# First mixer's attention in a fused graph network layer pair: the divisors of the linear attention taken per node and head, and spread by ScalarE and TensorE, in place of four wide reciprocals on VectorE

## The chip, the cores and the metric

The kernel runs on one core of a Trainium2 chip. A core has four engines that matter here: TensorE (PE in the profile, with PEld for its weight loads), VectorE (DVE), ScalarE (ACT) and GpSimd (POOL), and queues for transfers, among them that of SyncE (SP). The metric is the device time of one execution in microseconds (us). TensorE runs at one of two clock levels, 1.2 or 2.4 GHz; the profile gives the granted clock as a share of the full one.

## The reference, cut to what matters

The whole program is two graph layers over 625 nodes of 256 features: a relational convolution, a linear-attention mixer with a small feed-forward part, an 8-expert and a 64-expert block, and a second convolution and mixer. The change concerns the attention of the first mixer only:

```python
q = (x @ Wq + bq).reshape(B, L, 8, 32)
k = (x @ Wk + bk).reshape(B, L, 8, 32)
v = (x @ Wv + bv).reshape(B, L, 8, 32)
q_phi, k_phi = phi(q), phi(k)            # x + 1 where x > 0, else exp(x)
kv = einsum('blhd,blhe->bhde', k_phi, v)
k_sum = k_phi.sum(axis=1)
z = 1.0 / (einsum('blhd,bhd->blh', q_phi, k_sum) + 1e-06)
out = einsum('blhd,bhde,blh->blhe', q_phi, kv, z)
out = out.reshape(B, L, 256) @ Wo + bo
x = layernorm(x + out, ln1_g, ln1_b)
```

Here B is 1 and L is 625. z has one value for each node and head, 625 x 8.

## The kernel before, in words

The 625 nodes are 5 tiles of 125 (TP = 125, NT = 5); the 256 features are 2 chunks of 128 (KD = 2), each with 4 heads of 32. Feature-major tensors such as `qphi` and `xT2` have the 128 features of a chunk on the partitions and the nodes along the row. A feature-major product is made in two halves of 313 columns (HN), one per PSUM bank, in banks 6 and 7.

The attention isn't a stage of its own. The first part of the program builds adjacency sums from the 20,625 edges in 55 groups (EG). For each group VectorE makes three one-hot tables and a weighted window (L2059 and tensor operations), ScalarE spreads the coefficients for the window (`expand`, L1618), TensorE multiplies (`window_sums`, 15 pairs of small matmuls, L1049 and L1051), and VectorE adds the result into the adjacency table two groups later (the flush, recorded on L1783, the line of the helper `tt`). The mixer is cut into pieces that are hung between the groups by hand: each engine has a list `order` of (slot, piece). TensorE runs a piece of slot k behind the matmuls of group k. ScalarE runs it behind the expansion for group k+2. VectorE runs it in the round that flushes group k and prepares group k+2. Engines are in order, so whatever stands behind a piece that waits has to wait too. Between the pieces, VectorE loads the window's start into a register ahead of each flush (L2066).

The pieces around the change: `key_value_sums` makes `kvbd` and `ksbd`, block-diagonal 128x128 tables per chunk, of the key-value products and of the key sums. `attend(i)` has chunk j = i // 2 and half hf = i % 2: TensorE multiplies `ksbd` (L960) and `kvbd` (L961) with the half of `qphi`. So the divisor of a head appears 32 times over, once for each feature. VectorE then adds 1e-6 (L1980), takes the reciprocal of the 128x313 (L1981), multiplies into `xT2` (L1982) and waits for its own product. `attended(t)` is the product with `wo` per node tile (L968) and two additions. `norm_sums` (L1818) starts the layer norm, and `project(q)` (L1008) are the first large products of the relational convolution. TensorE's project(0) needs four attended tiles, and project(1) all five. The slots are:

| piece | slots before |
|---|---|
| key_value_sums | 13 (VectorE 14) |
| attend 0 to 3 | 15, 16, 17, 18 |
| attended 0 to 4 | 19 to 23 |
| norm_sums (VectorE) | 24 |
| project(0), project(1) | 25 |

Each semaphore counts: `m_mm` the products of TensorE for the mixer, `m_out` what VectorE has taken out, `m_pre` and `m_exp` the hand-over to ScalarE for the exponentials.

## Time and profile before

| what | value |
|---|---|
| time, median of 3 runs | 896.24 us (894.99 to 896.62) |
| the profiled execution | 898.02 us, its span 896.4 us |
| TensorE busy | 724.3 us (81%) |
| VectorE busy | 474.1 us (53%) |
| ScalarE busy | 164.5 us (18%) |
| mean granted clock of TensorE | 0.928 |

The span is the time from the first to the last instruction of the profiled execution. Busy shares are means over stages that have different limits; the edge groups with the mixer's pieces fill about the first third of the span. The clock is 1.00 at 2.4 GHz and 0.50 at 1.2 GHz, and a value in between is a mean over the stretch.

### The profile page before, as it was taken

To read this page: it belongs to the slowest core of one execution; us is meant where nothing else is said; L and a number is where in the kernel's file an instruction comes from. 1 tells how busy PE (TensorE), PEld (TensorE's weight loads), DVE (VectorE), ACT (ScalarE), POOL (GpSimd) and SP (SyncE) were. 2 spreads that over 40 slices of the span, in tenths; PEclk is the share of its full clock that TensorE was granted. 3 is DMA by queue.
4 is the path that set the end of the run, shared out by engine and by line. 5 is a ranking of instruction groups with operands and counts; after the bars stand their busy time and mean duration, and the time that the engine had idled before them with its cause. 6 is when DMAs were issued, how large, how long until landed. Compare 5 with 4: busy or idle time off the path is not lost.

```text
span 896.4 us, 13765 instructions
## 1 busy us (share of the span) xinstructions
PE 724.3 (81%) x5065; PEld 518.2 (58%) x5075; DVE 474.1 (53%) x1110; ACT 164.5 (18%) x366; POOL 224.1 (25%) x237
## 2 busy tenths in 40 slices
PE   2456767898999967999997788876868899998881
PEld 1345556787788745899964556643424455554440
DVE  7535888856657574311116256688677733333223
ACT  0310221222421001433311021121200012221110
POOL 4000000000000001333310777777120134444310
PEclk9997988899999975999999899998898999999996
DMA  3450110000000016799927256666409489999962
GB/s 108 91 172 1 37 59 1 1 1 1 1 2 2 2 58 230 232 315 322 322 84 263 85 140 186 173 175 162 128 18 407 134 290 402 402 403 402 405 269 88
DMA packets 82273, 147.32 MB, mean 164 GB/s; under 512 B 10413, under 2 KB 54989, under 8 KB 82195
## 3 DMA queue, kind: packets, MB, share of 16 engines
q1 hardware_dynamic: 67622, 115.08, 36.3%
q0 software_dynamic: 11408, 28.34, 11.0%
q10 hardware_dynamic: 3165, 2.88, 0.9%
q8 instruction: 46, 0.75, 0.3%
q14 instruction: 32, 0.26, 0.1%
HBM read 128.25 MB, written 21.47 MB: 167 GB/s over the span
## 4 chain that ended last, share of the span: by engine, by line
PE 53%; DVE 20%; DMA 11%; issue 3%; SPq 1%; DVEq 1%; ACT 1%; POOL 1%; POOLq 0%; ACTq 0%
PE ps L1225 6%; PE ps L1239 5%; PE ps L1023 5%; PE ps L1386 5%; DMA arena<-in_L_ffn_W_dram 5%; PE ps L1518 4%; PE ps L897 4%; PE ps L1049 4%; PE ps L1541 4%; DVE arena L1783 4%; DVE arena L2568 2%; DMA rows<-in_L_ffn_W_dram 2%; PE ps L1008 2%; PE ps L996 2%; PE ps L1051 2%
## 5 line engine op out<-in xcount | busy, mean ns | idle before, releaser
L735 POOL DMA_INDIRECT big<-xn_rows,spots x46 | 45.4, 987 | 413.0 <-DVE spots L2193 327.7
L1049 PE MATMUL ps<-big 125*128 125x144 bf16 x825 | 91.7, 238 | 14.6 <-issue 7.7
L1783 DVE TENSOR_TENSOR arena<-arena,ps 125x400 f32 x110 | 58.0, 527 | 79.9 <-PE ps L1051 63.9
L1049 PEld LDWEIGHTS ps<-big 125*128 125x128 bf16 x825 | 82.6, 105 | 20.0 <-issue 9.2
L1051 PE MATMUL ps<-big 125*128 125x64 bf16 x825 | 89.6, 202 | 0.0
L1051 PEld LDWEIGHTS ps<-big 125*128 125x128 bf16 x825 | 80.5, 103 | 6.9 <-issue 4.2
L1783 DVE TENSOR_TENSOR big<-ps,b1cols 128x512 f32<-128x512 f32 x32 | 22.1, 692 | 107.4 <-PE ps L1527 107.4
L2568 DVE TENSOR_TENSOR_SCAN arena<-arena,ps 128x512 f32<-128x512 bf16 (+1 forms) x41 | 51.6, 1258 | 41.0 <-PE ps L1404 31.8
L1386 PE MATMUL ps<-arena,kept 125*128 125x512 bf16 (+1 forms) x225 | 56.7, 411 | 17.3 <-DVE arena L2568 15.9
L799 POOL DMA_INDIRECT mixw<-btab,srcs x56 | 55.6, 993 | 48.1 <-DMA btab<-yb 31.3
L853 PE MATMUL ps<-zerob 128*128 128x512 bf16 x257 | 65.2, 405 | 1.6 <-DVE big L2324 0.8
L2059 DVE TENSOR_SCALAR big<-iota,srcf 125x640 bf16<-125x640 f16 x165 | 58.1, 381 | 0.0
L1225 PE MATMUL ps<-big,arena 128*128 128x128 f32 x448 | 54.4, 281 | 2.6 <-issue 1.4
L1225 PEld LDWEIGHTS ps<-big,arena 128*128 128x128 f32 x448 | 54.0, 198 | 3.8 <-issue 3.2
L740 POOL DMA_INDIRECT ys<-big,goes x32 | 32.6, 1018 | 89.5 <-ACT big L1758 87.0
L1618 ACT COPY picks<-big 125x624 bf16<-125x624 bf16 x55 | 38.0, 709 | 84.3 <-DVE big L1783 83.9
L799 POOL DMA_INDIRECT kept<-btab,srcs x48 | 49.0, 1022 | 14.9 <-issue 14.3
L1518 PE MATMUL ps<-arena,big 128*64 128x512 f32 x192 | 46.5, 605 | 7.5 <-DMA arena<-in_L_ffn_W_dram 7.3
L1239 PE MATMUL ps<-arena,big 128*128 128x256 f32 x224 | 50.7, 380 | 0.0
L1386 PEld LDWEIGHTS ps<-arena,kept 125*128 125x128 bf16 x225 | 22.5, 107 | 47.9 <-DVE arena L2568 18.5
L1541 PE MATMUL ps<-arena,big 128*64 128x256 f32 x384 | 45.6, 379 | 1.3 <-issue 1.3
L853 PEld LDWEIGHTS ps<-zerob 128*128 128x128 bf16 x267 | 27.0, 103 | 32.6 <-issue 6.9
(388 smaller groups left out, 1196.5 us busy)
## 6 DMA issues: line engine op xcount, KB each, us to landing
arena<-in_L_ffn_W_dram SPq DMA_DIRECT2D x64, 1024.0 KB, 12.8
arena<-in_L_ffn_W_dram POOLq DMA_DIRECT2D x12, 1024.0 KB, 6.7
rtab<-arena SPq DMA_DIRECT2D x40, 256.0 KB, 3.7
arena<-new_node SPq DMA_DIRECT2D x40, 128.0 KB, 3.4
rows<-in_L_ffn_W_dram SPq DMA_DIRECT2D x4, 1024.0 KB
mixw<-in_L_ffn_W_dram SPq DMA_DIRECT2D x4, 1024.0 KB, 19.7
turned<-in_L_ffn_W_dram SPq DMA_DIRECT2D x4, 1024.0 KB, 19.6
kept<-in_L_ffn_W_dram SPq DMA_DIRECT2D x4, 1024.0 KB, 19.9
```

The source lines that it names most:

```text
L799: pool.indirect_dma_start(fetched[i][:, 4 * h + j, :], None, btab.ap(), bass.IndirectOffsetOnAxis(ap=srcs[:, c:c + 1].bitcast(U32), axis=0 ...
L853: pe.matmul(ps[:, bank, :], zerob[:, 0:128], zerob[:, :], start=True, stop=True)
L1049: pe.matmul(psflat[:, at:at + K2 * WIN], ohs[:, s, u, t * TP:t * TP + 128], pieces[:, 0:K2 * WIN], start=first and t % 2 == 0, stop=False, ...
L1051: m = pe.matmul(psflat[:, at + K1 * WIN:at + K2 * WIN], ohs[:, s, u, t * TP:t * TP + 128], pieces[:, K2 * WIN:KC * WIN], start=False, stop ...
L1225: m = pe.matmul(ps[:, 2 + 2 * (c % 2) + h, m_ * 128:(m_ + 1) * 128], fw1[:, c % 2, k, (4 * h + m_) * 128:(4 * h + m_ + 1) * 128], fxT[:, c ...
L1239: m = pe.matmul(ps[:, 6 + c % 2, 0:D], fh[:, c % 2, k, :], fw2[:, c % 2, k, :], start=(k == 0), stop=(k == 7))
L1386: m = pe.matmul(ps[:, 6 + b % 2, 0:n], split[:, t, k, :], onehot[:, i % 2, t, h * MB:h * MB + n], start=(k == 0 and t == 0), stop=(k == 2 ...
L1518: m = pe.matmul(ps[64 * e:64 * e + 64, 2 + s % 2, :], xeT[:, s % 2, k, 64 * e:64 * e + 64], ew[s % RING][0][:, e, k * H1:(k + 1) * H1], st ...
L1541: m = pe.matmul(ps[64 * e:64 * e + 64, 6 + s % 2, 0:D], hact[:, s % 2, k, 64 * e:64 * e + 64], ew[s % RING][1][:, e, k * D:(k + 1) * D], s ...
L1783: return v.tensor_tensor(out, p, q, op)
L2059: return v.tensor_scalar(ohs[:, s, u, :], iota16[0:EP, :], col, None, ALU.is_equal)
L2568: v.tensor_tensor_scan(runs[:, b % 2, 0:n], arep[:, b % 4, 0:n], ps[:, 6 + b % 2, 0:n], runs[:, (b - 1) % 2, MB - 1:MB] if b else -3e38, A ...
```

## The change

The divisors are now computed with the nodes on the partitions: `weight_sums` multiplies each node tile of `qphi` with four columns of the key sums, one per head, for both chunks, so that all divisors stand in one 125x40 piece of PSUM bank 6. `shares` on VectorE adds 1e-6 and takes the reciprocal there. `spread_shares` on ScalarE copies each value 32 times into `yb` (125x1280). `turn_shares(j)` on TensorE transposes the five tiles of a chunk, and `keep_shares(j)` on ScalarE copies them into `xT2`. The attend pieces multiply `kvbd` alone, and VectorE multiplies the result in place into `xT2`. The halves are now 375 and 250 columns (three and two tiles), in banks 6 and 7. Two attend pieces share a slot: weight_sums and shares are in slot 15, the turns and copies in 16 and 17, attend 0 and 1 in 18, attend 2 and 3 in 19. attended(t) moves one slot back, to 20 to 24, and its last one shares slot 24 with norm_sums. `ksbd` is now written in 4 of its 128 columns.

```diff
--- before.py
+++ after.py
@@ -318,6 +318,7 @@
                    kept2[:, 0:2048].rearrange("p (e n) -> p e n", e=2)])
         RING = len(ew)
 
+        share = tmpf[0:TP, 0:NT * KD * 4]
         lst = tmpf[:, 2 * D:2 * D + 6 * KD].rearrange("p (c n) -> p c n", c=KD)
         lmv = tmpf[:, 2 * D + 6 * KD:2 * D + 8 * KD].rearrange("p (c n) -> p c n", c=KD)
         lrs = tmpf[:, 2 * D + 8 * KD:2 * D + 9 * KD]
@@ -372,6 +373,7 @@
         tr_mm, tr_copied = sem("tr_mm"), sem("tr_copied")
         m_mm, m_out, m_pre, m_exp = sem("m_mm"), sem("m_out"), sem("m_pre"), sem("m_exp")
         m_relu = sem("m_relu")
+        weights_mm, shares_out = (m_pre, KD + NT), (m_exp, KD + NT)
         moe_w = [sem("moe_w0"), sem("moe_w1")]
         moe_used = sem("moe_used")
         moe_h, moe_act, moe_y, moe_acc = sem("moe_h"), sem("moe_act"), sem("moe_y"), sem("moe_acc")
@@ -483,6 +485,8 @@
                 most()
                 eng.nop()
 
+        HALVES = ((0, 3), (3, NT))
+
         def is_last(s):
 
             return isinstance(s, int) and s in (NFULL - 1, NBLK - 1)
@@ -954,11 +958,30 @@
                                       start=(t == 0), stop=(t == NT - 1))
                 product(m)
 
+            def weight_sums():
+                pe.wait_ge(m_out, 8)
+                for t in range(NT):
+                    for j in range(KD):
+                        at = (t * KD + j) * 4
+                        m = pe.matmul(ps[0:TP, 6, at:at + 4], qphi[:, j, t * TP:(t + 1) * TP], ksbd[:, j, 0:4],
+                                      start=True, stop=True)
+                m.then_inc(weights_mm[0], 1)
+
+            def turn_shares(j):
+                pe.wait_ge(shares_out[0], shares_out[1] + 1 + j)
+                for t in range(NT):
+                    bk, off = (6, t * TP) if t < 4 else (7, 0)
+                    m = pe.transpose(ps[:, bk, off:off + TP], yb[:, t, j * 128:(j + 1) * 128], ident[0:TP, 0:TP])
+                m.then_inc(weights_mm[0], 1)
+
             def attend(i):
                 j, hf = i // 2, i % 2
-                pe.wait_ge(m_out, 8 + i)
-                pe.matmul(ps[:, 6, 0:HN], ksbd[:, j, :], qphi[:, j, hf * HN:(hf + 1) * HN], start=True, stop=True)
-                product(pe.matmul(ps[:, 7, 0:HN], kvbd[:, j, :], qphi[:, j, hf * HN:(hf + 1) * HN],
+                t0, t1 = HALVES[hf]
+                if i < 2:
+                    pe.wait_ge(shares_out[0], shares_out[1] + 3)
+                else:
+                    pe.wait_ge(m_out, 8 + i - 1)
+                product(pe.matmul(ps[:, 6 + hf, 0:(t1 - t0) * TP], kvbd[:, j, :], qphi[:, j, t0 * TP:t1 * TP],
                                   start=True, stop=True))
 
             def attended(t):
@@ -1028,9 +1051,10 @@
             order = [(0, list_rows), (1, lambda: loop_product(0)), (2, lambda: loop_product(1)), (3, turn_vectors),
                      (4, lambda: queries(0)), (6, lambda: queries(1))]
             order += [(7 + t, lambda t=t: keys_values(t)) for t in range(NT)]
-            order += [(13, key_value_sums)]
-            order += [(15 + i, lambda i=i: attend(i)) for i in range(4)]
-            order += [(19 + t, lambda t=t: attended(t)) for t in range(NT)]
+            order += [(13, key_value_sums), (15, weight_sums)]
+            order += [(16 + j, lambda j=j: turn_shares(j)) for j in range(KD)]
+            order += [(18 + i // 2, lambda i=i: attend(i)) for i in range(4)]
+            order += [(20 + t, lambda t=t: attended(t)) for t in range(NT)]
             order += [(at, lambda q=q: project(q)) for q, at in enumerate(PROJECT_AT)]
             order += [(READY[0] + 1 + i // 3, lambda i=i: aggregate(0, i)) for i in range(NB0 * NT)]
             order += [(35, lambda: mixed_turn(0)), (36, lambda: mixed_turn(1))]
@@ -1599,6 +1623,16 @@
                 nc.scalar.activation(tmpr[:, (t % 2) * D:(t % 2 + 1) * D], tmpr[:, (t % 2) * D:(t % 2 + 1) * D],
                                      ACT.Exp).then_inc(m_exp, 1)
 
+            def spread_shares():
+                act.wait_ge(weights_mm[0], weights_mm[1] + 2)
+                nc.scalar.copy(yb[:, :, :].rearrange("p t (c f) -> p (t c) f", f=32),
+                               share[:, :].unsqueeze(2).to_broadcast([TP, NT * KD * 4, 32])).then_inc(shares_out[0], 1)
+
+            def keep_shares(j):
+                act.wait_ge(weights_mm[0], weights_mm[1] + 3 + j)
+                nc.scalar.copy(xT2[:, j, 0:4 * TP], ps[:, 6, 0:4 * TP])
+                nc.scalar.copy(xT2[:, j, 4 * TP:N], ps[:, 7, 0:TP]).then_inc(shares_out[0], 1)
+
             def keep_hidden_half(i):
                 act.wait_ge(m_mm, 18 + i)
                 c = VCOL["b1"] + i // 2
@@ -1621,6 +1655,8 @@
             order = [(5, lambda: query_exp(0)), (6, lambda: query_exp(1))]
             order += [(7 + t, lambda t=t: key_exp0(t)) for t in range(NT)]
             order += [(13, zero_results)]
+            order += [(15, spread_shares)]
+            order += [(16 + j, lambda j=j: keep_shares(j)) for j in range(KD)]
             order += [(at, lambda q=q: keep_projected(q)) for q, at in enumerate(PROJECT_AT)]
             order += [(25, lambda: sqrt_of(rstd[:, :], rstd[:, :], 2))]
             order += [(37 + i // 3, lambda i=i: keep_hidden_half(i)) for i in range(16)]
@@ -1967,19 +2003,24 @@
                     mark(tt(kvbd[:, j, :], ps[:, 6 + j, 0:128], headmask[:, :], ALU.mult))
                     mark(v.tensor_copy(scr[:, j:j + 1], ps[:, 6 + j, 128:129]))
                     step.wait()
-                    m = v.tensor_scalar(ksbd[:, j, :], headmask[:, :], scr[:, j:j + 1], None, ALU.mult)
+                    m = v.tensor_scalar(ksbd[:, j, 0:4], headmask[:, :].rearrange("p (h f) -> p h f", h=4)[:, :, 0],
+                                        scr[:, j:j + 1], None, ALU.mult)
                     if j == KD - 1:
                         m.then_inc(m_out, 1)
                     else:
                         mark(m)
 
+            def shares():
+                dve.wait_ge(weights_mm[0], weights_mm[1] + 1)
+                done(v.tensor_scalar(share[:, :], ps[0:TP, 6, 0:NT * KD * 4], 1e-6, None, ALU.add))
+                v.reciprocal(share[:, :], share[:, :]).then_inc(weights_mm[0], 1)
+
             def attend(i):
                 j, hf = i // 2, i % 2
                 dve.wait_ge(m_mm, 9 + i)
-                t3 = tmpf[:, hf * HN:(hf + 1) * HN]
-                done(v.tensor_scalar(t3, ps[:, 6, 0:HN], 1e-6, None, ALU.add))
-                done(v.reciprocal(t3, t3))
-                tt(xT2[:, j, hf * HN:(hf + 1) * HN], ps[:, 7, 0:HN], t3, ALU.mult).then_inc(m_out, 1)
+                t0, t1 = HALVES[hf]
+                part = xT2[:, j, t0 * TP:t1 * TP]
+                tt(part, ps[:, 6 + hf, 0:(t1 - t0) * TP], part, ALU.mult).then_inc(m_out, 1)
                 dve.wait_ge(m_out, 9 + i)
 
             def attended(t):
@@ -2029,9 +2070,9 @@
             order = [(0, edge_lists), (1, keep_rows_list), (2, lambda: add_loop(0)), (3, lambda: add_loop(1)),
                      (4, keep_vectors), (5, lambda: queries(0)), (6, lambda: queries(1))]
             order += [(7 + t, lambda t=t: keys_values(t)) for t in range(NT)]
-            order += [(14, key_value_sums)]
-            order += [(15 + i, lambda i=i: attend(i)) for i in range(4)]
-            order += [(19 + t, lambda t=t: attended(t)) for t in range(NT)]
+            order += [(14, key_value_sums), (15, shares)]
+            order += [(18 + i // 2, lambda i=i: attend(i)) for i in range(4)]
+            order += [(20 + t, lambda t=t: attended(t)) for t in range(NT)]
             order += [(24, lambda: norm_sums(17)), (25, lambda: normalised(ya, ya, last=False)),
                       (26, lambda: scale("ln1_g")), (27, first_shift), (34, lambda: add_part(0)), (35, lambda: mixed_turn(0)),
                       (36, lambda: mixed_turn(1)), (37, add_bias)]
```

## Rows read from the trace of the kernel before

**Rows 1.** The page: busy time, share of the span and instructions of each engine.
```profile
PE 724.3 (81%) x5065; PEld 518.2 (58%) x5075; DVE 474.1 (53%) x1110; ACT 164.5 (18%) x366; POOL 224.1 (25%) x237
```

**Rows 2.** The chain that ended last, 121 to 167 us, by line.
```profile
by line: DVE arena L1783 19.0%; DVE tmpf L1981 18.5%; DVE big L2059 17.4%; DVE big L1783 7.7%; DVEq L2066 7.6%; issue 6.0%; DVE ya L1783 5.8%; DVE turned L1783 4.3%; PE ps L1049 4.3%; DVE tmpf L1980 3.5%; PE ps L1051 1.8%; DVE weights L1783
```

**Rows 3.** Busy time by stretch: us, engines (instructions), granted clock, DMA.
```profile
121.40:166.60 45.20, 30.59 (x336) 25.64 (x337) 38.09 (x83) 5.68 (x8) 0.00 (x0) 0.81 0.02 8
166.60:216.20 49.60, 49.60 (x436) 43.73 (x434) 28.59 (x78) 14.37 (x33) 0.00 (x0) 0.96 0.01 1
```

**Rows 4.** VectorE's timeline: start, length, operation, idle before it.
```profile
122.32 0.57 DVE L1783 TENSOR_TENSOR arena<-arena,ps 125x400 f32 x1 [0.92 <-issue]
...
124.49 0.48 DVE L1980 TENSOR_SCALAR tmpf<-ps 128x313 f32<-128x313 f32 x1
125.00 2.12 DVE L1981 RECIPROCAL tmpf<-tmpf 128x313 f32<-128x313 f32 x1
127.15 0.48 DVE L1783 TENSOR_TENSOR turned<-ps,tmpf 128x313 f32<-128x313 f32 x1
128.84 0.57 DVE L1783 TENSOR_TENSOR arena<-arena,ps 125x400 f32 x1 [1.20 <-issue]
...
147.63 0.57 DVE L1783 TENSOR_TENSOR arena<-arena,ps 125x400 f32 x1 [0.85 <-DVE turned L1783]
```

**Rows 5.** TensorE's timeline: an attend piece and the first attended.
```profile
134.20 1.41 PE L960 MATMUL ps<-turned,ksbd 128*128 128x313 f32 x2 [3.82 <-DVE turned L1783]
...
146.93 2.04 PE L968 MATMUL ps<-mixw,turned 128*125 128x256 f32 x4 [3.87 <-DVE turned L1783]
```

**Rows 6.** Timeline, 164 to 172 us: TensorE and VectorE enter the projections.
```profile
164.03 0.30 PE L1049 MATMUL ps<-big 125*128 125x144 bf16 x1 [2.21 <-DVE big L1783]
...
165.18 0.57 DVE L1783 TENSOR_TENSOR arena<-arena,ps 125x400 f32 x1 [0.41 <-issue]
...
166.62 5.50 PE L1008 MATMUL ps<-arena,xnT 128*125 128x256 f32 x16
...
167.34 1.72 DVE L1818 BATCH_NORM_STATS2 stats<-ya 125x6 f32<-125x256 f32 x5
...
171.96 0.23 PE L1049 MATMUL ps<-big 125*128 125x144 bf16 x1
```

**Rows 7.** Timeline and groups: prices of the nearest operations.
```profile
693.09 2.40 PE L1103 MATMUL ps<-wr,xnT 128*125 128x64 f32 x20 [0.88 <-DVE xnT L1798]
...
112.39 4.06 PE L953 MATMUL ps<-big,kept 125*128 125x129 f32 x20
...
219.50 0.72 PE L978 MATMUL ps<-ident,ya 125*128 125x125 f32 x5 [1.89 <-DVE x L1783]
...
325.51 0.20 DVE L1783 TENSOR_TENSOR picks<-ps,rb 125x40 f32<-125x40 f32 x1 [0.89 <-PE ps L1103]
...
322.45 0.19 DVE L1806 RECIPROCAL rstd<-rstd 125x5 f32<-125x5 f32 x1
...
L1723 ACT COPY arena<-ps 128x512 f32<-128x512 f32 x40 | 23.2, 585 | 118.9 <-PE ps L1404 66.9 <-DMA rtab<-arena 52.0
...
137.33 0.71 ACT L1618 COPY picks<-big 125x624 bf16<-125x624 bf16 x1 [5.44 <-DVE big L1783]
```

**Rows 8.** Timeline: what starts behind TensorE, and one window at full clock.
```profile
172.16 0.37 ACT L1611 COPY kept<-ps 125x256 f32<-125x256 f32 x1 [1.10 <-PE ps L1008]
...
188.42 0.23 PE L1049 MATMUL ps<-big 125*128 125x144 bf16 x1
...
189.80 1.97 PE L1008 MATMUL ps<-arena,xnT 128*125 128x256 f32 x8
...
190.11 0.57 DVE L1783 TENSOR_TENSOR arena<-arena,ps 125x400 f32 x1 [1.61 <-PE ps L1051]
```

**Rows 9.** Busy time by stretch of 2 us: two slices with their clock.
```profile
168.00:170.00 2.00, 2.00 (x6) 1.57 (x5) 1.51 (x9) 0.00 (x0) 0.00 (x0) 0.50 0.00 0
...
218.00:220.00 2.00, 0.51 (x5) 1.00 0.00 0
```

## The prediction, made before the kernel was changed

> **What bounds the kernel now.** I read the page first, for the whole: TensorE is busy 81% of the span and VectorE 53%, so no engine is the limit everywhere [rows 1], and the change is worth what its own stage makes of it. The diff touches the pieces of slots 14 to 24 of the edge groups, so next I took the chain that ended last over the stretch that holds them. From 121 to 167 us its entries are nearly all VectorE, and the reciprocal (L1981) alone is 18.5% of it, 8.5 us [rows 2]. The stage table says the same by busy time: from 121.4 to 166.6 VectorE has 38.1 of 45.2 us and TensorE 30.6 at a granted clock of 0.81, with 336 matmuls; from 166.6 to 216.2 TensorE is busy all 49.6 us, VectorE 28.6 [rows 3]. So the attention stretch is paced by VectorE, and the reader is to see where that ends: at 166.62, when TensorE enters the projections (L1008) [rows 6].
>
> VectorE's own timeline shows one attend group: a body of flush, one-hots and weighting from 122.32 to 124.49 (2.17), then 0.51 for adding 1e-6, 2.15 for the reciprocal, 0.48 for the product, and the next flush at 128.84 [rows 4]. The four such groups last from 122.32 to 147.63, 25.3 us. The five groups with attended(t) last from 147.63 to 165.18, 17.55 us, or 3.45 each and 0.32 more for the one that builds the next window compare [rows 4, 6]. After one more body, the sums of the layer norm start at 167.34 [rows 6]. TensorE stood idle 3.8 us ahead of one attend and 3.9 ahead of the first attended [rows 5].
>
> **The change, step by step.** I replay the stage on the clock of the old trace. A window (30 small matmuls) takes 1.4 us at 2.4 GHz (188.42 to 189.80) and 2.6 at 1.2 GHz (164.03 to 166.62) [rows 6, 8]. VectorE starts 0.3 us after the matmul it waits for, ScalarE 0.2 after; I allow 0.1 back to TensorE [rows 6, 8].
>
> *Removed.* Four adds and four reciprocals of 313 columns, 4 x (0.51 + 2.15) = 10.6 us of VectorE, all on the path; and the wide sums on TensorE, two passes per attend, which lay partly under waits.
>
> *weight_sums.* 10 products of 4 columns are 20 passes with a full weight load each. The nearest rows: 20 passes of 64 columns in 2.40 us at the full clock, 20 of 129 columns in 4.06 with the clock mostly down [rows 7]. The clock fell just here in the old trace, so I take 3.65: 121.25 to 124.9. Window 16 queues behind it and ends at 127.0 (one part at each level).
>
> *shares.* VectorE's group 15 body ends at 124.3; it waits until 125.2. The add costs 0.20 (a 125x40 operation on PSUM). The reciprocal of 40 columns isn't in the trace: between 0.19 (5 columns) and 2.12 (313) lie 6.25 ns a column, so 0.41 [rows 4, 7]. Done at 125.85. The 0.4 us that a group costs between piece and flush is covered by the wait for window 16: flush 16 at 127.3, a wait of 1.45.
>
> *spread_shares.* ScalarE writes 125x1280. 256 columns took 0.37 and 512 took 0.585, so 0.83 ns a column and 1.22; by the bf16 copy with a spread operand (0.71 for 624) 1.46 [rows 7, 8]. I take 1.3: done 127.2. It lies beside window 16. Queued behind it is the expansion for the next group, 0.7 us, due only at 128.9.
>
> *turn_shares, keep_shares.* Five transposes took 0.72 [rows 7]. The two copies per half, 500 and 125 columns, are 0.8 together by the same slope. So: turn 0 from 127.25, window 17 to 129.35, copy 0 under it to 128.95, turn 1 to 130.05, window 18 to 131.45, copy 1 under it to 131.05. These copies are costed at nothing because a window covers each; uncovered, each costs VectorE 0.8. Groups 16 and 17 have no piece of VectorE now, so it runs bodies at the pace of the windows: flush 17 at 129.65, body to 131.8, flush 18 at once.
>
> *attend, two in a group.* Products of 375 and 250 columns need 1.2 us of TensorE together, and end at 132.7; window 19 to 134.1. VectorE's body 18 (with the window compare, 2.49) ends 134.3, its two in-place products (0.55 and 0.45 by the 313-column row) 135.35, and after waiting for its own product the next flush comes 0.85 later, 136.2 [rows 4]. Group 19 the same: flush 20 at 140.3.
>
> So groups 15 to 19 cost VectorE 18.0 us: five bodies 11.2, shares 0.6, four products 2.1, two gaps 1.7, three waits 2.5 (0.9 and 1.45 named above, 0.15 at window 17). The old four groups cost 25.3; the saving is 7.3, and the moved attended(t) pieces now start at 140.3 instead of 147.63. Four of them (14.1) bring flush 24 to 154.4; its body, the fifth attended and the norm's wait bring the norm sums to 157.5 instead of 167.34. **VectorE is 9.85 earlier**: 2.5 more than the 7.3, because the fifth attended now fills the group that had the norm alone and saves a gap and a body.
>
> *What TensorE makes of it.* Window 25 can start when body 23 ends, 153.1, window to 154.5, first projection to 156.3; the second needs the last attended, 157.5, and ends at 159.35. In the old trace the same two projections run from 166.62 to 171.96, 5.34 for 16 passes: 1.8 for the second at the full clock and 3.6 for the first at the lower one [rows 6]. That is 12.6 earlier, more than VectorE's 9.85, since the old kernel entered them with the lower clock from 164 on (granted 0.50 at 168 to 170) [rows 9]. If the clock falls at the same place again (window 2.6, first projection 3.6), they end at 161.2: 10.8 earlier. The dip followed an idle of 2.21 us [rows 6]; the new groups leave some 1.1 us idle each, so I weight the first more: **12.0**. Behind it, VectorE hands over body 25 at 163.1 and TensorE asks for it at 164.3, so TensorE sets the pace from there, and what follows moves as a whole. The weight loads of later layers start when compute frees their buffers, so they move too.
>
> The profiled execution was 898.02 us, its span 896.4, so this one should be 886.0. It was 1.8 above the median of the runs; from 896.24 the forecast is **884.2**.
>
> **A rule against it.** In the row of the stage table that holds five transposes the granted clock is 1.00, at 218 to 220 us with TensorE busy 0.51 of 2 us [rows 9]. The Trainium skill (TensorE: Matmul & The Clock Gate, Part 4: PE-mode transpose) states that transposes do not count as busy for the clock. This case's trace neither keeps nor breaks that, since other matmuls stood around them; by the rule, turn_shares would bring the lower clock, which is the second rival.
>
> **Rivals.**
> *Hand-overs in a row* (0.18). The values go VectorE, ScalarE, TensorE, ScalarE, TensorE, ScalarE, TensorE before the first product. If the windows don't cover the copies (2 x 0.8), the spread costs 1.46 and queues an expansion (0.7), and weight_sums needs 4.06, VectorE loses 2 to 4 us more; with the dip as before, the gain is 5 to 9.5, time 887 to 891. For it: six hand-overs. Against: ScalarE is busy 5.7 of 45.2 us [rows 3].
> *The lower clock throughout* (slower, 0.05). If TensorE stays at 1.2 GHz from 121 on, the stage becomes TensorE's: weight_sums 4.1, ten windows 26, turns 2.6 (twice the 0.72, with the hand-overs left bare), attends 5.6 and attended 10.2 (1.41 and 2.04 each, as those two groups took behind their idle times), projections 7.2 (twice 3.6), waits 1.5, together 57.2 [rows 5, 7]. From 121.25 that ends at 178.45, against 171.96: 6.5 slower, about 902.7. The full clock in all gives 12.6 the other way, so it decides from about two thirds of the stretch spent at 1.2 GHz. Against: the old stretch had 0.81 despite idles of 3.9 us, and this one is denser.
> *No gain at the end* (within 0.2%, 0.04): about two thirds at the lower clock, or the gain given back by dips later; 896.2. For a give-back nothing in the stages from 166.6 speaks.
> *More than 14* (0.07): the clock holds from 121 on, weight_sums 2.4, window 16 at 125.0, and attends a further 1.5 earlier; 880 to 882.
>
> **Chances and range.** The forecast case, a gain of 10 to 14, has 0.66. Faster by over 0.2% (1.8 us, about what a measurement of this kernel can tell from no change) has 0.91, within it 0.04, slower 0.05. The range takes the forecast case, part of the hand-overs and the edge of the high clock: 881 to 888.
>
> **What the new profile would show.** Reciprocal one row of 125x40 near 0.41 us; spread near 1.3; 20 passes of weight_sums in 2.4 to 4.1; VectorE waiting once for weight_sums and once for window 16 and not for ScalarE; flush 20 near 140 and norm sums near 157.5; TensorE's second projection done between 159 and 161, granted clock above 0.81 over the stretch; from there every stage as long as before. I would be wrong if ScalarE's copies end the waits of TensorE for over 1 us each, if the clock in the stretch is lower than 0.81, or if a stage behind 216 us grows.

## The result, and the profile after

The changed kernel takes 891.8 us (median of 7 runs, 888.89 to 894.01), the kernel before in the same measurement 896.62 us. The ratio on record is 0.9929 (95% interval 0.9907 to 0.995); the quotient of the two medians is 0.9946, which lies in the same interval. The kernel is faster by about 0.7%, but the forecast was 884.2 us in a range of 881 to 888, and the time is above that range. The profiled execution took 891.35 us, where 886.0 was expected; its span is 889.6. A second measurement gave 889.90 us against 898.19, a ratio of 0.9906 (0.9869 to 0.9943). One later run of `after_pad2` (1001.04 us) and one of the kernel before (1245.33 us) fell in a slower state, with a mean granted clock of 0.735 and 0.566, and are left out of what is compared below.

The page, first part, and the chain that ended last from 122 to 158 us, by line; they answer to [rows 1] and [rows 2]:

```profile
PE 725.7 (82%) x5097; PEld 518.4 (58%) x5097; DVE 464.4 (52%) x1104; ACT 166.7 (19%) x371; POOL 224.8 (25%) x237
```

```profile
by line: DVE arena L1819 20.6%; DVE big L2100 18.4%; PE ps L966 9.5%; PE ps L1073 8.5%; DVE ya L1819 8.3%; DVE big L1819 8.0%; issue 7.1%; DVEq L2107 5.3%; DVE turned L1819 5.0%; PE ps L1075 3.8%; PE ps L974 3.0%; DVE weights L1819 1.8%; DV
```

VectorE lost 9.7 us of busy time, and its reciprocal has gone from the chain. In its place stand weight_sums (L966) with 9.5% and the first turn (L974) with 3.0%. The next view gives busy time by stretch (us, engines with instructions, granted clock, DMA), to be held against [rows 3]:

```profile
122.20:155.30 33.10, 27.39 (x345) 24.48 (x345) 26.20 (x70) 9.37 (x15) 0.00 (x0) 0.90 0.03 12
155.30:204.90 49.60, 48.72 (x452) 43.07 (x450) 30.84 (x83) 14.27 (x33) 0.00 (x0) 1.00 0.00 1
```

The granted clock of the stage rose from 0.81 to 0.90, and a stretch of 49.6 us behind it, as long as the one in [rows 3], is at the full clock throughout, where it was 0.96 before. VectorE's timeline of the changed kernel (start, length, operation, idle before it), beside [rows 4] and [rows 6]:

```profile
123.05 0.57 DVE L1819 TENSOR_TENSOR arena<-arena,ps 125x400 f32 x1 [1.07 <-issue]
...
125.48 0.20 DVE L2015 TENSOR_SCALAR tmpf<-ps 125x40 f32<-125x40 f32 x1 [0.18 <-PE ps L966]
125.72 0.40 DVE L2016 RECIPROCAL tmpf<-tmpf 125x40 f32<-125x40 f32 x1
128.22 0.57 DVE L1819 TENSOR_TENSOR arena<-arena,ps 125x400 f32 x1 [2.10 <-PE ps L1075]
...
131.11 0.57 DVE L1819 TENSOR_TENSOR arena<-arena,ps 125x400 f32 x1 [0.64 <-PE ps L1075]
...
137.60 0.57 DVE L1819 TENSOR_TENSOR arena<-arena,ps 125x400 f32 x1 [0.85 <-DVE turned L1819]
...
141.61 0.57 DVE L1819 TENSOR_TENSOR arena<-arena,ps 125x400 f32 x1 [0.85 <-DVE turned L1819]
...
158.78 1.73 DVE L1854 BATCH_NORM_STATS2 stats<-ya 125x6 f32<-125x256 f32 x5
```

These are the flushes of groups 15, 16, 17, 19 and 20, with `shares` between the first two. VectorE waits twice in a place of its own, 0.18 us for weight_sums and 2.10 for window 16, then 0.64 for window 17. Nowhere does it wait for ScalarE. TensorE and ScalarE over the same groups, against the prices in [rows 7]:

```profile
122.04 3.41 PE L966 MATMUL ps<-ksbd,turned 128*125 128x4 f32 x20 [2.13 <-DVE ksbd L2006]
...
127.88 1.28 PE L974 MATMUL ps<-ident,yb 125*128 125x125 f32 x5
...
130.79 0.74 PE L974 MATMUL ps<-ident,yb 125*128 125x125 f32 x5
...
132.74 1.30 PE L984 MATMUL ps<-turned,kvbd 128*128 128x375 f32 x4
...
158.80 1.99 PE L1031 MATMUL ps<-arena,xnT 128*125 128x256 f32 x8 [0.88 <-DVE ya L1819]
...
160.90 0.23 PE L1073 MATMUL ps<-big 125*128 125x144 bf16 x1
```

```profile
126.15 1.26 ACT L1628 COPY yb<-tmpf 125x1280 f32<-125x1280 f32 x1 [9.58 <-DVE tmpf L2016]
...
129.20 0.57 ACT L1633 COPY turned<-ps 128x500 f32<-128x500 f32 x1 [1.17 <-PE ps L974]
129.67 0.27 ACT L1634 COPY turned<-ps 128x125 f32<-128x125 f32 x1
```

The second projection ends at 160.90, where it ended at 171.96 [rows 6], so it comes 11.1 us earlier in these two profiles. But the two spans differ by 6.8 us only. Part of the rest is before the stage. TensorE's timeline at its first window sums, and the first flush on VectorE, before:

```profile
37.31 0.30 PE L1049 MATMUL ps<-big 125*128 125x144 bf16 x1 [7.71 <-issue]
...
40.25 0.57 DVE L1783 TENSOR_TENSOR arena<-arena,ps 125x400 f32 x1 [7.24 <-PE ps L1051]
```

and the same two places after:

```profile
36.12 0.30 PE L1073 MATMUL ps<-big 125*128 125x144 bf16 x1 [6.53 <-issue]
...
39.62 0.23 PE L1075 MATMUL ps<-big 125*128 125x64 bf16 x1 [1.81 <-issue]
...
41.05 0.57 DVE L1819 TENSOR_TENSOR arena<-arena,ps 125x400 f32 x1 [8.04 <-PE ps L1075]
```

The changed kernel begins its windows 1.2 us earlier, but TensorE then stands still for 1.81 us in the middle of one ("issue": nothing that the profile shows releases it), and the first flush is 0.8 late. The other part is behind the stage. Stretches of 2 us in the same code, before and after:

```profile
305.00:307.00 2.00, 2.00 (x11) 1.75 (x10) 0.00 (x0) 0.00 (x0) 0.00 (x0) 1.00 0.05 12
```

```profile
294.00:296.00 2.00, 2.00 (x6) 1.59 (x5) 0.00 (x0) 0.00 (x0) 0.00 (x0) 0.50 0.01 4
```

At the lower clock 6 matmuls are done where 11 were. But this dip doesn't belong to the changed kernel: the kernel before has it at the same code in its three other profiles (from 303.0, 304.5 and 302.0 us), and the first, on which the forecast was made, is the only one without it. In its third profile:

```profile
304.00:306.00 2.00, 2.00 (x6) 1.67 (x7) 0.00 (x0) 0.00 (x0) 0.00 (x0) 0.63 0.04 12
```

At 686 us a run of useless products (`keep_running`, which holds TensorE busy while the expert lists are made) is hit as well in this profile, before and after:

```profile
695.54 5.13 PE L853 MATMUL ps<-zerob 128*128 128x512 bf16 x23
```

```profile
686.15 7.03 PE L857 MATMUL ps<-zerob 128*128 128x512 bf16 x24
```

In the second and third profile of the changed kernel this run takes 5.13 us, as before.

### The profile page after: what moved, and what is told of

Read it like the earlier page. It is cut to its first block, busy times and chain, and to the rows that moved or that the text cites. A ratio compares the mean times of both kernels' runs of the same rounds, so it can differ in the third digit from the quotient of the medians.

```text
span 889.6 us, 13820 instructions
## 1 busy us (share of the span) xinstructions
PE 725.7 (82%) x5097; PEld 518.4 (58%) x5097; DVE 464.4 (52%) x1104; ACT 166.7 (19%) x371; POOL 224.8 (25%) x237
## 4 chain that ended last, share of the span: by engine, by line
PE 56%; DVE 19%; DMA 9%; issue 3%; SPq 2%; POOL 1%; ACT 1%; DVEq 1%; POOLq 0%; ACTq 0%
PE ps L1249 6%; PE ps L1263 5%; PE ps L1046 5%; PE ps L1542 5%; PE ps L1410 5%; PE ps L1565 4%; PE ps L1073 4%; PE ps L901 4%; DVE arena L1819 3%; DVE arena L2609 3%; DMA rows<-in_L_ffn_W_dram 2%; DMA arena<-in_L_ffn_W_dram 2%; PE ps L1019 2%; PE ps L1075 2%; DVE ya L1819 2%
## 5 line engine op out<-in xcount | busy, mean ns | idle before, releaser
L1073 PEld LDWEIGHTS ps<-big 125*128 125x128 bf16 x825 | 81.6, 104 | 17.9 <-DVE big L1819 8.7
L1075 PEld LDWEIGHTS ps<-big 125*128 125x128 bf16 x825 | 79.7, 103 | 7.8 <-issue 4.9
L857 PE MATMUL ps<-zerob 128*128 128x512 bf16 x267 | 68.5, 412 | 0.9 <-DVE big L2365 0.9
L803 POOL DMA_INDIRECT kept<-btab,srcs x48 | 49.8, 1037 | 14.6 <-issue 14.3
```

The source lines that it names most:

```text
L803: pool.indirect_dma_start(fetched[i][:, 4 * h + j, :], None, btab.ap(), bass.IndirectOffsetOnAxis(ap=srcs[:, c:c + 1].bitcast(U32), axis=0 ...
L857: pe.matmul(ps[:, bank, :], zerob[:, 0:128], zerob[:, :], start=True, stop=True)
L1073: pe.matmul(psflat[:, at:at + K2 * WIN], ohs[:, s, u, t * TP:t * TP + 128], pieces[:, 0:K2 * WIN], start=first and t % 2 == 0, stop=False, ...
L1075: m = pe.matmul(psflat[:, at + K1 * WIN:at + K2 * WIN], ohs[:, s, u, t * TP:t * TP + 128], pieces[:, K2 * WIN:KC * WIN], start=False, stop ...
```

## The experiments

Theories: *code place* (the added instructions move where TensorE has to wait for its program), *clock* (dips at other places behind the stage), and *floor* (the stage's gain is lost since something later doesn't move). Three rivals of the prediction, the hand-overs, the lower clock throughout and no gain, are answered by the profile above.

**The same kernels again**, for how far one profile can be trusted. No edit.

> The kernel before, unchanged, for a second profile of it. Theory 1 (the stage gain of 12.1 us is real and five later microseconds hang on where TensorE's clock falls): the starts of the edge groups and of the norm sums agree with the first profile within 1 us, while the stages behind 290 us move by 1 to 4 us with the places of the low clock. Theory 2 (something in the changed kernel itself lengthens the later stages): this profile agrees with the first within 0.5 us in every stage from 290 us on.

> The changed kernel, unchanged. Both theories: faster than before by 4 to 8 us. Theory 1: the norm sums again start near 158.8 us and the second projection ends near 160.6, but the clock's low stretches behind 290 us stand at other places, and the give-back of 1.7 us at 294 and at 686 us is smaller or stands elsewhere. Theory 2: the give-backs of 1.7 us stand at the same two places.

> The kernel before once more, for its third profile. If the 12.1 us of the stage from 110 to 175 us are partly the first profile's bad luck, this one ends that stage 1 to 3 us earlier than the first, as the second did (2.4). If the first profile is typical, it is within 0.5 us of it.

> The changed kernel once more, for its third profile. If the later losses are chance, those behind 290 us (together 3.8 and 4.1 us in the two profiles of it so far, against 1.8 in the second one of before) fall below 2 or stand in other stages. If they belong to the changed kernel they are 3.5 to 4.5 again, with 1.9 to 2.2 of them between 290 and 325.

The kernel before took 897.31 and 898.86 us (one run each), the changed one 889.90 (median of 6) and 892.64 (one run). The table takes the same instructions in two traces and shows how much longer or shorter the way between them is than in the first profile of before (us; stretches in that profile's time; runs are told of below):

| profile | 30–110 | 110–175 | 175–290 | 290–362 | 362–600 | 600–712 | 712–886 |
|---|---|---|---|---|---|---|---|
| before, 2nd | -0.1 | -2.4 | 0.1 | 2.1 | 0.1 | -0.6 | 0.0 |
| before, 3rd | 0.9 | -1.6 | 0.2 | 1.4 | 0.6 | -0.6 | -0.2 |
| before, 4th (before_pad) | -1.2 | -2.4 | 0.1 | 1.8 | 0.7 | -0.6 | 0.2 |
| after, 1st | 0.8 | -12.1 | 0.3 | 1.2 | 0.6 | 1.8 | 0.8 |
| after, 2nd | 0.7 | -12.2 | 0.4 | 3.3 | 1.5 | -0.5 | 0.1 |
| after, 3rd | 1.0 | -12.2 | 0.4 | 3.4 | 1.7 | 0.4 | -0.2 |
| after_pad2 | 0.0 | -12.0 | 0.0 | 0.9 | 1.3 | -1.0 | -0.3 |
| after_filler | 2.4 | -12.0 | 0.0 | 0.8 | 1.6 | 3.2 | -0.3 |
| after_both | 1.8 | -12.9 | 0.0 | 3.3 | 1.5 | -0.8 | -0.4 |
| after_nowait | 1.0 | -14.3 | 0.0 | -0.8 | -0.6 | -1.5 | 0.3 |
| nowait_pad2 | -0.7 | -12.9 | 0.0 | 3.3 | 0.9 | -0.6 | 0.1 |
| after_shortwide | 0.1 | -10.8 | 1.0 | 7.8 | 1.0 | 0.1 | 0.7 |
| before_pad2 | 1.5 | -1.6 | 0.2 | 7.9 | 1.2 | 1.5 | -0.1 |
| after_delay | 2.3 | -2.7 | 0.0 | 1.8 | 0.9 | 2.3 | -0.2 |
| before_nowait | -0.9 | -2.8 | 1.0 | 3.5 | 2.0 | -0.9 | 0.5 |

The stage is 12.2 us shorter than in the first profile in all three profiles after, within 0.1. But the first profile of before was itself the slowest of four in that stage. Against the mean of the four the stage gained 10.6, and the spans (mean 896.05 before, 890.03 after) differ by 6.0. So 4.6 us are given back: 0.9 before the stage and 3.7 behind it, of which 1.3 lie between 290 and 362, 0.9 between 362 and 600 and 1.0 between 600 and 712.

Neither theory of these runs came out whole. The profiles of before differ by 2.1 us behind 290, as the clock theory says. But the changed kernel lost 4.4, 4.4 and 5.3 us behind 290 in its three profiles, and the kernel before 0.0, 1.6, 1.2 and 2.1, so the loss isn't chance of one profile either. The first two dips behind the stage (208.4 and 293.8 us in the changed kernel) are in all three profiles after, and at the same code in three of four before. Between 290 and 362 the length goes with the granted clock: 73.2 us at 0.79 in the first profile after, 75.3 at 0.75 in the other two, 72.0 to 74.1 at 0.77 to 0.79 before. That the clock is the cause of the whole loss isn't shown.

**The gain of the stage, taken apart.** First the reciprocal alone taken out of before, nothing put in its place:

```diff
-                done(v.reciprocal(t3, t3))
```

> The kernel before without its four reciprocals of 128x313; the attention is multiplied by the divisor instead of by its reciprocal, so the division is left out. It prices the part of the saving that the reciprocal alone holds: VectorE's four attend groups should shrink by 4 x 2.15 = 8.6 us and the norm sums start near 158.7. Theory 1 (gains are carried, clock dips add noise of some microseconds): total 5 to 9 us faster than before. Theory 2 (the changed kernel's own new work costs later): all 8.6 us arrive at the end, more than the change gave.

Without the division the program ends up, behind 870 us, in a branch for other data, so its time (2101 us) says nothing and only the stretches ahead of it count. The norm sums start at 157.44 us, where 158.7 was expected. The stage took 10.5 us less than in the first profile of before, 8.9 less than in the mean. Four reciprocals with their hand-overs are 8.6 [rows 4]. Its mean granted clock is 0.91 too, against 0.81 to 0.84 in the profiles of before and 0.90 in those after, so a part of the 8.9 may be TensorE's faster products. Then four useless reciprocals of the old width put back into the changed kernel, one ahead of each product:

```diff
                 part = xT2[:, j, t0 * TP:t1 * TP]
+                done(v.reciprocal(tmpf[:, 0:HN], tmpf[:, 0:HN]))
```

> The changed kernel with a useless reciprocal of 128x313 ahead of each of the four products of attend, 8.6 us of VectorE put back in the same place. Theory 1 (what the stage gives is carried): total rises by 6 to 10 us over the changed kernel, to 897 to 902. Rival (a floor behind the stage, such as the transfers of the expert weights at the end, takes what is gained there): the total rises by less than 4 us.

Measured 901.52 us, ratio 1.0024 (0.9998 to 1.0049), 11.6 above the changed kernel in the same measurement. VectorE's timeline, one of the four and the norm sums:

```profile
137.40 2.10 DVE L2023 RECIPROCAL tmpf<-tmpf 128x313 f32<-128x313 f32 x1
...
169.65 1.73 DVE L1854 BATCH_NORM_STATS2 stats<-ya 125x6 f32<-125x256 f32 x5
```

The profiled stage is 9.5 us longer than in the changed kernel, and the total rose by more than the 6 to 10 us expected, so time added to this stage comes out at the end in full. *Floor* falls.

**VectorE's wait for its own product.**

```diff
-                dve.wait_ge(m_out, 9 + i)
```

> The changed kernel without VectorE's wait for its own product in attend; TensorE waits for it by the same semaphore anyway. Theory 1 (VectorE paces the stage and its gain is carried): the gap ahead of flushes 19 and 20 falls from 0.85 to 0.40 us, the norm sums start 0.9 to 1.0 earlier, and the total falls by about 1 us over the changed kernel. Rival (TensorE or the hand-overs pace it): the norm sums stay within 0.3 us.

> The kernel before without VectorE's wait for its own product in attend (four times). If VectorE paces the stage in the old kernel as in the changed one, the gap ahead of four flushes falls from 0.85 to 0.40, the norm sums start about 1.8 us earlier, and the total falls by about 2 us. If TensorE paces it, no change. It also tells whether the 4 us by which the changed kernel without this wait beat the changed kernel belong to the wait or to the clock.

In the changed kernel: 885.74 us, 0.9874 (0.9835 to 0.9913), span 880.5, the shortest of all profiles. VectorE's timeline shows the flush right behind the two products, without the 0.85 us of the changed kernel (0.40 was expected):

```profile
135.91 0.87 DVE L1819 TENSOR_TENSOR turned<-ps,turned 128x375 f32<-128x375 f32 x2
136.69 0.56 DVE L1819 TENSOR_TENSOR arena<-arena,ps 125x400 f32 x1
```

The stage lost 2.1 us more in this profile. But the same edit stands in two kernels below (after_both and nowait_pad2), and there the stage is only 0.7 and 0.9 us shorter than without it, at a granted clock of 0.87 against 0.90 here; 0.9 to 1.0 was expected. The three pairs with and without the wait (0.9874 to 0.9906, 0.986 to 0.9903, 0.985 to 0.9874) all point the same way, by 0.2 to 0.4%, though in each pair the intervals overlap. In the kernel before the same edit gave 897.68 us, 0.9998 (0.9976 to 1.002). Its profiled stage was shorter than the first profile's by 2.8, against 1.6 in the mean, so a part of the gain is seen there (the gap ahead of the flushes fell to 0.33 us, and the norm sums start at 165.01), and it is given back behind the stage (span 898.6). Why the one kernel keeps it and the other doesn't isn't settled.

**Fewer of the useless products at 686 us**, alone and with the edit above:

```diff
-            keep_running(24, 5)
+            keep_running(16, 5)
```

> The changed kernel with 16 instead of 24 idle matmuls (they only keep TensorE busy) between the second router's logits and its slot sums. Theory 1 (a low clock met the filler, which is on the path there at either level): the slot sums start 4.2 us behind the filler's start instead of 6.9, or 5.1 at the full clock, and the total falls by 0.7 to 2.5 us. Rival (VectorE sets the time there and the filler is covered): no change within 0.3 us, or a loss by a lower clock behind it.

> The changed kernel without the wait in attend and with 16 instead of 24 idle matmuls ahead of the second router's slot sums, to beat both kernels. Theory 1 (both lie on the path; the clock's low stretches add some microseconds either way): 884 to 887 us on a chip where before has 898, a ratio of 0.984 to 0.989, with a stage from 110 to 175 us 14 us shorter than the first profile of before. If the filler is worth nothing, it equals the kernel without the wait alone, 0.987.

890.33 us, 0.9903 (0.9875 to 0.993) alone, and 886.15 us, 0.986 (0.9823 to 0.9897) together. Neither stands apart from its partner without the edit (0.9906, 0.9874). The 1.9 us that the first two profiles show there are real in those two, but not in the medians. From the start of the useless products to the next work (L1154) it is 4.96 us with 24 of them at the full clock (after_again), and 4.13 with 16 (after_both), the last 0.73 of it waiting for VectorE. So less than a microsecond can be had there. In the profile of after_filler the lower clock fell on this place, and the stretch from 600 to 712 is 3.2 us longer than in the first profile of before. The stage of after_both is 12.9 us shorter, where 14 was expected.

**The place of the code.** Ahead of the group loop that runs, TensorE's program holds another one for widely spread edges, which runs on no such data; it holds each piece once more, so that the change lengthens it too. Four kernels change that never-run branch alone. One adds 46 empty instructions, one 22 products:

```diff
                     piece()
+                for _ in range(46):
+                    pe.nop()
```

> The kernel before with 46 empty instructions added to TensorE's program in the branch for wide windows, which this data never runs; they only push the code that does run further back. In all profiles of the changed kernel TensorE's first window, 36 to 41 us, is cut by an idle of 1.5 to 2 us that nothing releases, and the edge groups start 0.7 to 1.0 us later than before. If the place of the code does it, this kernel shows such a second idle inside the first window too, and group 0 is flushed 0.8 to 2 us later than 40.4. If the pieces themselves or the data do it, the first flush stays at 40.3 to 40.5.

The compiled program held no instruction more, so it tests nothing, and this is the kernel before a fourth time (896.61 us, one run). The same place, with products that are kept:

```diff
                     piece()
+                keep_running(22, 7)
```

> The kernel before with 22 matmuls (44 instructions with their weight loads) in the branch for wide windows, which this data never runs. By the place of the code: an idle without a releaser appears inside the first window or elsewhere in TensorE's stream, the first flush moves from 40.4 to 41 or later, and the total differs from before by 1 to 6 us. By the rival (the pieces or chance): first flush at 39.8 to 40.5, every stage within the spread of the profiles of before, total within 0.2%.

> The changed kernel with the same 22 matmuls in the branch that never runs. By the place of the code: the idle inside the first window moves or goes (first flush other than 41.0 to 42.3) and the stage from 325 to 362 us, where one placement lost 5.3 us, comes out otherwise than in the three profiles of the changed kernel (-0.7 to +1.3 against the first of before); the total moves by 1 us or more either way. By the rival: nothing moves, ratio 0.990 to 0.993.

In the kernel before, 22 products that are never executed cost 11 us, more than the 1 to 6 expected: 909.17, ratio 1.0126 (1.0089 to 1.0163). TensorE's timeline of that kernel:

```profile
39.79 0.23 PE L1051 MATMUL ps<-big 125*128 125x64 bf16 x1 [1.26 <-issue]
...
344.52 0.19 PE L1144 MATMUL ps<-kept 125*128 125x34 bf16 x1 [4.65 <-issue]
```

The cut in the first window is now in the kernel before, and a new one of 4.65 us stands in the first expert placing, where the kernel before ran ten such products on end:

```profile
337.64 0.48 PE L1143 MATMUL ps<-kept 125*128 125x34 bf16 x10 [7.27 <-DVE kept L1783]
```

The two stops are 5.9 of the 11 us. Against the mean of before the table has 2.0 us more between 290 and 362 beside the second stop, and 2.0 more between 600 and 712. Around the second stop the clock is low without a break from 325.5 to 366.5 us (the granted share is 0.50 over these 41 us, where the first profile of before has 30.8 us of it between 290 and 362). That the stop brought the low clock is likely, but not shown.

In the changed kernel the same 22 products take the cut away, and the time is lower: 887.54 us, 0.9874 (0.9838 to 0.9911), an interval that just touches that of 0.9929 and overlaps that of 0.9906. Its first window on TensorE and its first flush:

```profile
36.88 0.30 PE L1073 MATMUL ps<-big 125*128 125x144 bf16 x1 [7.29 <-issue]
...
39.82 0.57 DVE L1820 TENSOR_TENSOR arena<-arena,ps 125x400 f32 x1 [6.83 <-PE ps L1075]
```

The way from the start of the first window to the first flush shows the cut by itself: 2.94 us in after_pad2 and 2.94 to 2.95 in all four profiles of before, 4.93 in all three of the changed kernel, 4.38 in before_pad2. So the cut costs 1.4 to 2.0 us there. The first window doesn't start at the same time in each profile (36.12 to 37.52 us in these nine), so the first flush alone says less.

What TensorE waits for shows in the transfers. In the kernel with the cut at 39.79 the view of the transfers from 36 to 38 us (GB/s in 40 slices, then a queue's packets and MB) shows one packet on the queue of instructions at 37.5:

```profile
GB/s 31 23 38 44 44 23 51 44 23 31 23 0 8 0 0 0 0 0 0 0 0 0 0 0 0 0 0 0 0 0 328 0 0 0 0 0 0 0 0 0
...
q8 instruction: 1, 0.02, 2.9%
```

It starts at 37.51, takes 0.93 and carries 16 KiB; TensorE goes on 1.35 us after it has landed. The cut of the changed kernel ends at 39.62, 1.35 after such a packet (36.81 to 38.26), the one at 344.52 1.39 after one (341.98 to 343.13). The first window itself starts 1.47 after the first such packet before (34.91 to 35.84) and 1.46 after (33.72 to 34.67). There are 46 such packets in the kernel before, and nearly all of them land without any stop. That a late one is what holds TensorE is read from this lag, which is nearly the same at each stop, and from the runs that move the stops. The Trainium skill (Runtime: NRT & Kernel Launch, Instruction fetch mechanics) says that a taken branch whose target isn't loaded stalls until it is fetched; the trace agrees at the entry of the group loop, and shows that the block behind the target can be late too.

The opposite edit leaves weight_sums and turn_shares out of the never-run branch. It doesn't restore the old place exactly, since the attend pieces of that branch keep only one product of two:

```diff
             with pe.If(spread > 0):
+                skip[0] = True
                 wide_groups()
+                skip[0] = False
```

> The changed kernel with weight_sums and turn_shares left out of the branch for wide windows only, which this data never runs, so that the code that runs stands where it stood before. By the place of the code: the idle inside the first window is gone, the first flush is at 40.3 to 40.5, and the total is 0.7 to 1.5 us below the changed kernel's. By the rival (data or transfers): first flush at 41.0 to 42.3 as in the changed kernel, total the same.

897.39 us, 0.997 (0.9944 to 0.9996): the cut in the first window is gone (2.94 us from its start to the first flush, which comes at 40.92, between the two forecasts), but instead of 0.7 to 1.5 us faster the kernel is slower than the changed one by 0.4% (against 0.9929) to 0.6% (against 0.9906), 4 to 6 us. TensorE's timeline says where:

```profile
335.75 0.23 PE L1179 MATMUL ps<-kept 125*128 125x17 bf16 x3 [5.33 <-issue]
```

That ends 1.42 us after another packet of 16 KiB (333.09 to 334.33). So *code place* holds, and no length of the branch is good by itself; it depends on where the block borders fall.

**The better kernel.** The wait taken out and the 22 products put in, both edits as above:

> The changed kernel without the wait in attend, with the same 22 matmuls. By the place of the code the total is 1 us or more away from the 0.987 of that kernel unpadded; by the rival it is 0.985 to 0.989.

886.15 us, 0.985 (0.9814 to 0.9886), the lowest ratio of all, though not apart from 0.9874. It fits both forecasts, so it decides nothing between them. First flush at 40.08, norm sums at 156.45.

## Why the prediction was wrong, by its own steps

**What bounded the stage: right.** VectorE paced it, the chain lost the reciprocals, and putting them back puts the time back.

**Prices.** weight_sums was put at 3.65 and took 3.41 (4.36 in the runs where the clock was low throughout, against the 4.1 of the rival). The add took 0.20 (0.20), the reciprocal 0.40 (0.41), the spread 1.26 (1.3), the copies of a half 0.74 without their overlap (0.8: 129.20 to 129.94). The first turn took 1.28 where 0.72 was expected, since the lower clock, which fell at 123.1 for 6.8 us, still held; the second took 0.74. Window 16 was waited for 2.10 instead of 1.45, also by the clock, and window 17 0.64 instead of 0.15. The wait for an own product was 0.85, as taken.

**The order of waits: right in kind.** One for weight_sums (0.18; 0.9 was expected), one for window 16, none for ScalarE. The rival of hand-overs in a row didn't come: the copies ended under the windows, ahead of the next turn.

**Flush 20 at 141.6 (140.3), norm sums at 158.8 (157.5).** Of the 1.3, 0.8 came in ahead of the stage. (The terms for groups 15 to 19 add up to 18.1, not 18.0; nothing hangs on it.) From the first flush to the norm sums it took 117.7 us, against 127.1: 9.4 where 9.85 was forecast, and 10.3 over the means of four and three profiles.

**TensorE: the second projection 11.1 earlier (12.0).** With the 0.8 of the first window that is 11.9. The case without the dip was the one that came: the granted clock was 0.90 in the stage and 1.00 from 155.3 to 204.9 us. As for the rule weighed against the change (the Trainium skill, TensorE: Matmul & The Clock Gate, Part 4: PE-mode transpose), the clock came back to the full level at 129.9, in the middle of the window between the two turns, and it stayed there through the second; no run had transposes with nothing around them, so the rule is neither kept nor broken.

**The step that failed: "what follows moves as a whole", and with it the sum made from one profile.** The prediction put what comes behind the stage at nothing (a give-back stands only in its "no gain" rival, with "nothing in the stages from 166.6 speaks" for it), though none of its rows compares or prices a stage behind 220 us. Its own sign of being wrong came: stages behind 216 us grew. The stage's gain wasn't lost in the stage, nor at a floor. In the means, 12.0 forecast less 1.4 (the stage gave 10.6), less 0.9 before it, less 3.7 behind it is the 6.0 by which the spans differ. Two terms were missing:

1. *The baseline.* The forecast took 12.0 from the first profile, and from the median in the same breath. In that profile the stage was 1.6 us longer than in the mean of four, while its stretch from 290 to 362 was 1.3 shorter. Against the mean the stage gave 10.6.
2. *The rest of the program isn't constant.* The added instructions moved the places where TensorE has to wait for its program: a cut of 2.0 us in the first window, with the stretch from 30 to 110 us 0.9 longer in the mean. Between the changed kernel (0.9906, 0.9929) and the one with 22 never-run products (0.9874) lie 0.3 to 0.6%, with intervals that overlap. The other give-back, 3.7 us in the mean, lies in stretches where clock dips fall differently in each profile. The dip at 294 is hardly among its causes, since three of four profiles of before have it too. What sets the places of the others, and whether they explain the 3.7 us, isn't shown here.

With the 22 products the changed kernel has the ratio that was forecast (0.9874 against 884.2 / 896.24 = 0.9866). That agrees with a stage sized about right (its gain there is 10.4 us against the mean), but it is in part luck: the forecast took 12.0 for the stage, and in this one profile the rest of the program gave back nothing against the mean of before. How much of the 3.7 us is code and how much is clock stays open: the profile of after_pad2 differs from the mean of after by 0.8 us in the first window, 1.7 between 290 and 362 and 1.6 between 600 and 712, and it is one profile.

## What to carry to other kernels

Before a gain of 1% is subtracted from a total, profile the unchanged kernel three or four times and sum against the means by stage: here one stage alone varied by 2.4 us between profiles. Where a change adds or removes instructions ahead of or in a branch, look in the new trace for idle time with no releaser ("issue") in the middle of a run of products, and for an instruction packet just ahead of its end; a few instructions more or fewer in code that never runs may be worth more than the change. And a wait of an engine for its own result is worth an experiment of one line: here it was 0.7 to 2.1 us of the stage, and 0.2 to 0.4% in each of three pairs, none of them clear of its intervals.

## What the runs showed of the hardware

- TensorE goes on 1.25 to 1.58 us after a 16 KiB instruction packet has landed, at the start of the first window, in the cuts inside it and at the two stops in the expert placing, in all profiles (27 places; 1.58 at the first window of nowait_pad2). Such a stop is an idle of 1.3 to 1.8 us in the first window and 4.7 to 5.3 in the expert placing, where the transfer queues were full (the view of transfers shows nearly every slice at nine tenths).
- 22 products that never run changed the time by +1.26% in one kernel and by -0.3 to -0.6% in the other, there with overlapping intervals.
- The clock fell at 293.8 us in the changed kernel, behind 2 us in which TensorE was busy 0.61 us (292 to 294). In the first profile of before TensorE was busy 0.52 of 2 us at the same code (303 to 305), and the clock stayed at 1.00. So the same work met the dip in some executions and not in others.
- A reciprocal of 125x40 took 0.40 us and one of 128x313 2.12 [rows 4], on the line 0.15 + 0.0063 per column, which holds within 0.02 from 5 columns (0.19, [rows 7]) up.
- Float32 passes of few columns aren't cheaper. 20 passes with four columns each took 4.36 us where the clock was low throughout (nowait_pad2), and 20 with 64 columns 4.46 at the lower clock (after_filler; 2.40 at the full one [rows 7]). So a sixteenth of the columns saved 2%:

```profile
120.33 4.36 PE L966 MATMUL ps<-ksbd,turned 128*125 128x4 f32 x20 [2.02 <-DVE ksbd L2007]
```

```profile
686.56 4.46 PE L1127 MATMUL ps<-wr,xnT 128*125 128x64 f32 x20 [0.28 <-DVE xnT L1834]
```
